# Building a graph's adjacency by adding scatters instead of by sorted pairs and block products

**Trace summary.** One profiled execution on the slowest core, in us unless ns is written; L12 is line 12 of the kernel. 1 busy time (PEld: TensorE's weight loads), 2 busy tenths in 40 slices (PEclk: granted clock), 3 DMA queues, 4 the chain that ended last, 5 costly groups with the idle time before them and its releaser, 6 DMA issues.

```text
span 3486.7 us, 46957 instructions
## 1 busy us (share of the span) xinstructions
PE 2558.9 (73%) x9072; PEld 1555.6 (45%) x9073; DVE 1795.5 (51%) x4455; ACT 984.4 (28%) x2847; POOL 2048.1 (59%) x1919
## 2 busy tenths in 40 slices
PE   5556556556777777689999999999666656654994
PEld 4444444433444444434444444444444444432773
DVE  5333333368787887700478000111655555656788
ACT  2111111112566665500000000000222222222995
POOL 4655566431888788845037665653455555553996
PEclk9999999988899998889999999999767777776997
DMA  3000000001444444455444444444355555553894
GB/s 111 3 3 3 3 3 3 20 2 46 145 156 151 159 155 149 146 168 145 148 118 136 135 125 127 133 138 127 112 164 165 163 161 163 164 162 98 258 267 134
DMA packets 425668, 415.56 MB, mean 119 GB/s; under 512 B 85386, under 2 KB 411489, under 8 KB 424929
## 3 DMA queue, kind: packets, MB, share of 16 engines
q1 hardware_dynamic: 367681, 348.28, 31.9%
q0 software_dynamic: 57888, 66.23, 7.9%
HBM read 247.08 MB, written 167.17 MB: 119 GB/s over the span
## 4 chain that ended last, share of the span: by engine, by line
PE 42%; issue 18%; another core or an unknown queue 17%; SPq 11%; DVE 7%; DMA 2%; ACT 1%; DVEq 0%; ACTq 0%
PE psum L1006 22%; SPq L531 8%; PE psum L1126 6%; PE psum L1081 4%; PE psum L843 2%; PE psum L995 1%; PE psum L1072 1%; SPq L530 1%; DMA adjacency<-merged 1%; DVE digits L1577 1%; SPq L524 1%; PE psum L1048 1%; SPq L525 1%; PE psum L1003 1%
## 5 line engine op out<-in xcount | busy, mean ns | idle before, releaser
L698 POOL DMA_INDIRECT gath<-gat_rows,rec x416 | 399.6, 961 | 360.6 <-ACT digits L1342 169.9
L684 POOL DMA_INDIRECT rows_by_dst<-rec,place x392 | 386.6, 986 | 360.4 <-PE psum L1006 252.2
L921 PE MATMUL psum<-rhot,lw 128*128 128x256 f32 x1440 | 449.1, 454 | 179.5 <-DVE merged L1715 119.9
L642 POOL DMA_INDIRECT rows_by_pair<-rec,place x392 | 386.1, 985 | 279.8 <-DVE place L1489 163.6
L652 POOL DMA_INDIRECT rows_by_low_digit<-rec,place x392 | 414.5, 1057 | 227.7 <-issue 95.3
L1006 PE MATMUL psum<-a_t,acc 128*128 128x512 f32 x1200 | 527.5, 594 | 13.1 <-DMA a_t<-adjacency 13.1
L921 PEld LDWEIGHTS psum<-rhot,lw 128*128 128x128 f32 x1440 | 276.1, 218 | 352.6 <-issue 231.3
L1715 DVE SCALAR_TENSOR_TENSOR merged<-merged,same_of,psum 128x256 f32<-128x256 f32 x720 | 337.5, 479 | 121.5 <-DMA adjacency<-merged 62.9
L780 PE MATMUL psum<-table,ohhiT 32*128 32x16 f32 x784 | 202.0, 375 | 263.2 <-ACT table L1166 184.0
L1006 PEld LDWEIGHTS psum<-a_t,acc 128*128 128x128 f32 x1200 | 228.8, 191 | 284.5 <-issue 281.7
L1081 PE MATMUL psum<-x,acc 128*128 x832 | 297.1, 509 | 61.6 <-DVE acc L1941 43.0
(11 more groups left out here) (364 smaller groups left out, 3373.0 us busy)
## 6 DMA issues: line engine op xcount, KB each, us to landing
a_t<-adjacency SPq DMA_DIRECT2D x450, 256.0 KB
adjacency<-merged SPq DMA_DIRECT2D x721, 128.0 KB
gat_h_by_edge<-gath SPq DMA_DIRECT2D x104, 528.0 KB
gath<-gat_h_by_edge SPq DMA_DIRECT2D x104, 528.0 KB, 4.6
gath<-gat_rows,rec POOLq DMA_INDIRECT x416
rows_by_pair<-rec,place POOLq DMA_INDIRECT x392
rows_by_low_digit<-rec,place POOLq DMA_INDIRECT x392
rows_by_dst<-rec,place POOLq DMA_INDIRECT x392
```

Source lines behind the costliest of these rows:

```text
L642: pool.indirect_dma_start(out=rows_pair, in_=rec[:, c, :], out_offset=bass.IndirectOffsetOnAxis(ap=place[:, 0, c:c + 1], axis=0), in_offse ...
L684: pool.indirect_dma_start(out=rows_dst, in_=rec[:, c, :], out_offset=bass.IndirectOffsetOnAxis(ap=place[:, 0, c:c + 1], axis=0), in_offset ...
L698: pool.indirect_dma_start(out=gath[:, g % 4, c % 4, :], out_offset=None, in_=hh_dram, in_offset=bass.IndirectOffsetOnAxis(ap=rec_i[:, c, 0 ...
L921: pe.matmul(bank[j % 4][:, 0:SW], lw[:, p, j, :], rhot[:, p, j, :], start=True, stop=True).then_inc(s_bmm, 1)
```

**Old kernel.**

| What | Value |
|---|---|
| median of 3 runs | 3486.51 us (3481.17 to 3487.02) |
| the profiled execution | 3488.45 us, span 3486.7 us |
| PE busy | 2558.9 us (73%) |
| DVE busy | 1795.5 us (51%) |
| ACT busy | 984.4 us (28%) |
| POOL busy | 2048.1 us (59%) |
| granted TensorE clock, mean | 0.901 |
| DMA | 415.56 MB, 119 GB/s over the span |

**Reference program.**

```python
def reference(x, src, dst, edge_attr_3, edge_weight, ...):   # x 3125 x 256, 50000 edges, dst sorted
    # layer 0: three hops over one weighted graph
    H = x
    for i in range(3):
        Hn = segment_sum(H[src] * edge_weight[:, None], dst, num_segments=3125)
        H = (Hn @ Wn[i].T + bn[i]) + (H @ Ws[i].T + bs[i])
        if i != 2:
            H = elu(H)
    x = layernorm(x + H)
    # layer 1: attention over the edges (8 heads of 32), segment max and softmax by dst
    h = (x @ W.T).reshape(n, 8, 32)
    alpha = leaky_relu(h[src] . a_src + h[dst] . a_dst + relu(edge_attr @ edge_W.T + edge_b) . h[dst])
    out = segment_sum(h[src] * softmax_by_dst(alpha), dst) + bias
    return layernorm(x + out)
```

**Change tried.** The sort by pair and the block steps go. The adjacency becomes one row of cells, laid out tile by tile as the hops read it, cleared by 18 DMAs from ScalarE's queue. After the low-digit ranks, each group of 8 columns (1024 edges) is compared with itself: VectorE marks, for every edge, the edges of the group with the same cell, TensorE sums their weights, and the last edge of each set of equal ones keeps the total; the others are sent to spare cells. Then 8 indirect DMAs of 4-byte values add the totals to the cells, and the next group waits until they have landed. 70 scatters by low digit go ahead of the loop, one with each group, and the rest behind it with no pacing; the scatters by destination lose their pacing too. The digit ranks by destination move from hops 0 and 1 to hop 1 (counted from 0).

```diff
-        adj = dram("adjacency", [NBK + TRASH, P, SW])
+        adj = dram("adjacency", [CELLS, 1])
...
+            act.wait_ge(s_zero, 1)
+            for i in range(FILLS):
+                act.dma_start(adj[i * P * FILL:(i + 1) * P * FILL, :].rearrange("(p c) o -> p (c o)", p=P),
+                              zeros[:, :]).then_inc(s_zero, 16)
...
-            for g in range(GROUPS):
-                pool.wait_ge(s_pos, g + 1)
-                for c in range(g * U, g * U + U):
-                    pool.indirect_dma_start(
-                        out=rows_pair, in_=rec[:, c, :],
-                        out_offset=bass.IndirectOffsetOnAxis(ap=place[:, 0, c:c + 1], axis=0),
-                        in_offset=None).then_inc(s_scat, 16)
...
-            ahead = 2 * SEGS
-            for i in range(ahead):
+            for i in range(AHEAD):
                 by_low(i)
-            pool.wait_ge(s_lo, 9)
-            for t in range(STEPS):
-                if t >= 2:
-                    pool.wait_ge(s_bmm, U * t - U)
-                for j in range(RA, RA + RG):
-                    s = t * U + j
-                    nc.gpsimd.tensor_scalar(rhot[:, t % 2, j, :], iota_f[:, 0:SW], slo[:, s:s + 1], None,
-                                            ALU.is_equal).then_inc(s_r3, 1)
-                for i in range(ahead + ROUND_SCATTERS * t, min(ahead + ROUND_SCATTERS * (t + 1), EC)):
+            pool.wait_ge(s_zero, 1 + 16 * FILLS)
+            for t in range(GROUPS):
+                pool.wait_ge(s_left, 2 * t + 2)
+                pool.wait_ge(s_ptot, t + 1)
+                if t:
+                    pool.wait_ge(s_adj, 16 * U * t)
+                for c in range(t * U, t * U + U):
+                    pool.indirect_dma_start(
+                        out=adj, in_=total[:, c:c + 1],
+                        out_offset=bass.IndirectOffsetOnAxis(ap=place[:, 0, c:c + 1], axis=0),
+                        in_offset=None, compute_op=ALU.add).then_inc(s_adj, 16)
+                for i in range(AHEAD + PER_GROUP * t, min(AHEAD + PER_GROUP * (t + 1), EC)):
                     by_low(i)
-            for n, i in enumerate(range(ahead + ROUND_SCATTERS * STEPS, EC)):
-                pool.wait_ge(s_amm, BEATS[int(n * LOW_BEAT)])
+            for i in range(AHEAD + PER_GROUP * GROUPS, EC):
                 by_low(i)
...
-                        if n % BURST == 0:
-                            pool.wait_ge(s_amm, BEATS[DST_FROM + int(n * DST_BEAT)])
                         pool.indirect_dma_start(
                             out=rows_dst, in_=rec[:, c, :],
...
+            def key_rows(t, p, cold):
+                if not cold:
+                    pe.wait_ge(s_dup, U * t - U)
+                pe.wait_ge(s_kst, t + 1)
+                for j in range(U):
+                    i = pe.transpose(pair_rows(p)[:, j * P:(j + 1) * P], kst[:, p, j:j + 1].broadcast_to([P, P]), identf[:, :])
+                i.then_inc(s_row, 1)
+            def pair_sums(t, p, cold):
+                pe.wait_ge(s_dup, U * t + U)
+                if not cold:
+                    pe.wait_ge(s_ptot, t - 1)
+                for f in range(U):
+                    for j in range(f + 1):
+                        at = found_at(j) + (f - j) * P
+                        i = pe.matmul(pair_totals(p)[:, 3 * f:3 * f + 3], found[:, p, at:at + P],
+                                      w_parts[:, bass.ds(t * U + j, 1), :].rearrange("p c k -> p (c k)"),
+                                      start=j == 0, stop=j == f, skip_group_check=True)
+                i.then_inc(s_tot, 1)
...
+            def find_pairs(t, p, cold, last=False):
+                if not cold:
+                    dve.wait_ge(s_tot, t - 1)
+                    dve.wait_ge(s_left, 2 * t - 2)
+                dve.wait_ge(s_row, t + 1)
+                if not last:
+                    stage(t + 2, p)
                 for j in range(U):
+                    n = (U - j) * P
+                    v.scalar_tensor_tensor(out=found[:, p, found_at(j):found_at(j) + n], in0=pair_rows(p)[:, j * P:U * P],
+                                           scalar=key_f[:, bass.ds(t * U + j, 1)], in1=not_before[:, 0:n], op0=ALU.is_equal,
+                                           op1=ALU.mult, accum_out=left[:, p, j:j + 1]).then_inc(s_dup, 1)
+                dve.wait_ge(s_dup, U * t + U)
+                v.scalar_tensor_tensor(out=to_cell[:, p, :], in0=left[:, p, :], scalar=1.0, in1=cell[:, bass.ds(t * U, U)],
+                                       op0=ALU.is_equal, op1=ALU.mult).then_inc(s_left, 1)
+                dve.wait_ge(s_left, 2 * t + 1)
+                v.tensor_tensor(place[:, 0, bass.ds(t * U, U)], to_cell[:, p, :], spare_f[:, :], ALU.add).then_inc(s_left, 1)
+            def take_totals(t, p):
+                dve.wait_ge(s_tot, t + 1)
+                v.tensor_reduce(total[:, bass.ds(t * U, U)], pair_totals(p).rearrange("p (c k) -> p c k", k=3), X,
+                                ALU.add).then_inc(s_ptot, 1)
...
-                        t = a_t[:, q % NA, 0:width(g)]
-                        b = w * SG + 2 * g
-                        if g < NG - 1:
-                            sp.dma_start(t.rearrange("p (b c) -> p b c", b=2),
-                                         adj[b:b + 2, :, :].rearrange("b p c -> p b c")).then_inc(s_a[q % NA], 16)
-                        else:
-                            sp.dma_start(t, adj[b, :, 0:TAIL]).then_inc(s_a[q % NA], 16)
+                        sp.dma_start(a_t[:, q % NA, 0:width(g)], tile_of(g, w)).then_inc(s_a[q % NA], 16)
```

More of the change, by code:

```diff
@@ L39 @@
 HI = 32
[L40 to L58, removed]
+UP = 2 * U
+RUNG = 12
+LOW = 512
+LOW_BITS = 9
+TAILW = 64
+AHEAD = 70
+PER_GROUP = 1
+RANK_STEPS = {(1, 0): 20, (1, 1): 35 + 1 + 4, (1, 2): 30, (1, 3): 22}
+STARTS_AT, WORDS_AT = 34, 50
+PAD_STEP = 7
 FINAL = [(0, 9, 9), (9, 18, 18), (18, USED, 21)]
@@ L87 @@
 ROWS_STORED = 2 * (NG - 1)
-BEATS = [n * USED + w + 1 for n in range(HOPS * NG) for w in range(USED) if n % NG < NG - 1 or w % 4 == 0]
-assert (P - 1) * PAD_STEP + NS <= N
+WIDE = PADN * GC
+TAIL0 = (NG - 1) * WIDE
+SPARE0 = TAIL0 + PADN * TAILW + 4 * TAILW
+CELLS = 10038528
+FILLS = 18
+FILL = CELLS // (P * FILLS)
+FOUND = U * (U + 1) // 2 * P
+assert GC == LOW and TAIL <= TAILW and SPARE0 + P * U <= CELLS and P * FILLS * FILL == CELLS and CELLS < 1 << 24
+assert GROUPS % 2 == 1 and PADN * (PADN + 1) + PADN < 1 << 24
+assert (P - 1) * PAD_STEP + NCD <= N
 assert USED <= 1 << WBITS and 4 * WBITS <= 24
@@ L224, in build @@
         work = ExitStack()
[L225 to L238, removed]
+        src_i = sb("src_i", [P, EC], I32, work)
+        dst_i = sb("dst_i", [P, EC], I32, work)
+        w_in = sb("w_in", [P, EC], F32, work)
+        cut_i = sb("cut_i", [P, EC], I32, work)
+        group_i = sb("group_i", [P, EC], I32, work)
+        iota_i = sb("iota_i", [P, NC], I32, work)
+        lane_i = sb("lane_i", [P, 1], I32, work)
+        spare_i = sb("spare_i", [P, U], I32, work)
+        tri = sb("tri", [P, P], F32, work)
+        triu = sb("triu", [P, P], F32, work)
+        x_in = sb("x_in", [P, USED, D], F32, work)
+        wraw = sb("wraw", [P, 2, D], F32, work)
+        a_cols = sb("a_cols", [P, 2, 2], F32, work)
+        b_cols = sb("b_cols", [P, 2, HOPS, 2], F32, work)
+        headmask = sb("headmask", [P, P // HD], F32, work)
+        a_blocks = sb("a_blocks", [P, 2, 2 * HEADS], F32, work)
+        ew4 = sb("ew4", [4, D], F32, work)
+        ew_parts = sb("ew_parts", [4, 3, D], BF16, work)
+        w_parts = sb("w_parts", [P, EC, 3], BF16, work)
+        cell = sb("cell", [P, EC], F32, work)
+        stride = sb("stride", [P, EC], F32, work)
+        key_f = sb("key_f", [P, EC + U], F32, work)
+        kst = sb("kst", [P, 2, U], F32, work)
+        spare_f = sb("spare_f", [P, U], F32, work)
+        not_before = sb("not_before", [P, U * P], BF16, work)
+        found = sb("found", [P, 2, FOUND], BF16, work)
+        left = sb("left", [P, 2, U], F32, work)
+        to_cell = sb("to_cell", [P, 2, U], F32, work)
+        total = sb("total", [P, EC], F32, work)
+        work.close()
         work.close()
@@ L458, in group_windows, with tile_of, pair_rows, pair_totals @@
             return range(GW * g, min(GW * g + GW, USED))
+        def tile_of(g, w):
+            wide = GC if g < NG - 1 else TAILW
+            at = g * WIDE + w * P * wide
+            return adj[at:at + P * wide, :].rearrange("(p c) o -> p (c o)", p=P)[:, 0:width(g)]
         quads = [(b, min(4, NB - b)) for b in range(0, NB, 4)]
+        def pair_rows(p):
+            return psum[:, (4 + 2 * p) * 512:(6 + 2 * p) * 512]
+        def pair_totals(p):
+            return bank[2 + p][:, 0:3 * U]
+        def found_at(j):
+            return sum(U - i for i in range(j)) * P
         def own_term(g, b):
             return digits[:, (2 * g + b) * GC:(2 * g + b + 1) * GC]
+        G_BANK = (0, 4, 4)
         ahead_x = [(w, min(2, USED - w)) for w in range(0, USED, 2)]
```

(186 more changed lines are left out.)

337 lines of the change are left out of this document (57 added, 280 removed).

**Estimate beforehand.** The add loop was taken to set the pace: begun near 235 us, 49 groups of 14 us make 686 us, so the hops start near 921 us; with 1989 us unchanged behind them, 2910 us, range 2810 to 3070.

**After the run.** Change in run time: +8.6%.

The kernel got slower: 3792.57 us (median of 8 runs, 3784.5 to 3796.84) against 3489.73 us, a ratio of 1.0864 with a 95% interval of 1.0847 to 1.0881. The profiled execution has a span of 3786.6 us, 299.9 us more than before.

The account below looks back on a forecast made before the run.

Parts of the forecast that it names:

- the dropped waits: In the hops: 850 us of GpSimd scatters fit in about 950; unpaced, they may slow loads a little, counted as nothing.
- The adds: Add loop before the hops: sets the pace, 49 groups in turn at 14 us each, 686 us in all.
- the last add to land: End of each add group: waiting for the last add, partly hidden, leaves 2.5 us exposed.
- the issue: GpSimd in the add loop: 0.98 us plus 0.30 us gap per scatter, 1.28 us; nine make 11.5 us.
- The slow side that the prediction named: Add loop: adding scatters drain at 3 us each, 27 us a group, 1323 us, kernel about 3547 us; chance of slower 0.04.
- The hops do wait for the whole adjacency: Start of the hops: they cannot start until the whole adjacency lies in memory, at 1498.0 us in the kernel before.
- the digit ranks did start at once: Front of the kernel: digit ranks start near 20 us, keep their 188 us and end near 210 us.
- VectorE's comparisons: Add loop: eight comparisons covering 4608 columns a group stay under 10 us, hidden.
- the 40 MB of clearing: Before the adds: clearing runs on DMA queues meanwhile and should be done when the adds begin near 235 us.
- attention kept its time: Behind the adjacency: hops and attention together take 1989 us and are not changed in kind.
- The front of the kernel: Everything before the hops: they start near 921 us instead of 1498, 577 us less.

**Why the prediction was wrong.**

The prediction was 2910 us (2810 to 3070), faster; measured were 3792.57 us, slower.

**Main cause: the hops, because the pacing of the scatters went.** The kernel before let each record scatter that runs in the hops wait for one of their products; the change dropped those waits, and GpSimd then issued one every 1.30 us (310 us for 239). That is faster than the core sustains: after 35 to 40 us TensorE's instructions and VectorE's signals came late and TensorE got one instruction per 1.40 us, a crawl at a sixth of its pace, which lasted 340 us and then again 510 us. The hops took 1684 us instead of 949. With the two waits deleted from the old kernel and nothing else changed, that kernel took 3986.58 us against 3492.84 us; with a 0.33 us memset behind each scatter of the hops and nothing else changed, the new kernel took 3173.12 us. The step that failed is the one that set the dropped waits at nothing: "unpaced, they may slow loads a little ... I count that as nothing". It priced the scatters by GpSimd's time, 850 us of about 950, and found that they fit. It gave the waits no worth of their own, and it looked for a cost in the loads' bandwidth, where it is not: the DMA engines were about a tenth busy in the crawl. What the runs showed in its place are the 734 us by which the hops grew.

The trace of the kernel before held the sign. From 736 to 772 us, beside its digit ranks, GpSimd issues 28 low-digit scatters with no pacing, and after some 16 of them (20 us) the other engines stall; a window and a wait of VectorE from there:

```profile
760.00:775.00 15.00, 3.55 (x8) 1.67 (x8) 3.09 (x6) 0.37 (x1) 9.08 (x10) 0.55 0.02 3
...
775.74 0.62 DVE L1577 TENSOR_TENSOR digits<-psum,digits 128x448 f32<-128x448 f32 x1 [11.44 <-remote]
```

VectorE, busy 12 to 14 of 15 us in the windows from 775 us on, was busy 3.09 us in this one, with the DMA engines 2% busy.

**The adds were mis-sized, by 161 us.** A group was priced at 14 us: nine scatters of 1.28 us and 2.5 us for the last add to land, 686 us in all. Measured, an adding scatter costs GpSimd 1.555 us and the gap of 0.30 us, 1.86 us, and 8 of those, 0.99 us for the plain one and 0.94 us of waiting behind it come to 16.8 us; with 23 us of waits for VectorE's totals the loop ran 847 us, from 224 to 1071 us. So the landing was overpriced and the issue underpriced: an adding scatter was taken at the price of a plain one. The slow side that the prediction named, 3 us per add, did not occur.

**What held.** The hops do wait for the whole adjacency and for nothing before it; the digit ranks did start at once and the adds began at 224 us (forecast 235). That this came so near is partly luck: two of the seven groups of digit ranks took 30 and 46 us instead of some 16, beside 70 scatters without pacing. VectorE's comparisons stayed hidden, done at 604 us while the adds ran to 1068; the 40 MB of clearing was over by about 130 us, when the DMA traffic falls from 235 to 3 GB/s; attention kept its time (1032 us after 1039). The front of the kernel gained 427 us where 577 were forecast.

**With the crawl taken out, the forecast is still 263 us short** (3173 us with the memset of 0.33 us, against 2910): some 150 us are the front, which the adds make longer; some 78 us the hops (1069 to 2096 us, with a wait for the last low-digit scatters near 1450 us); and some 39 us what follows them, as the scatters by destination end 43 us after the hops instead of 40 us ahead of them. The forecast's own numbers left the sort little room, 850 us of GpSimd in about 950; at the 1.48 us per scatter of that run its 665 scatters take 984 us (an estimate).

**What stays open.** Which resource is overrun isn't shown. The runs point at a cost per DMA, since with scatters by destination of 64 rows instead of 128 the kernel took 3770.3 us and crawled the same; and what is late is signals too, since VectorE's wait for its own last result went up to 2.94 us. The Trainium skill (DMA: Bandwidth & Descriptors, "Why a DMA increments its semaphore by 16 and not by 1") states that a DMA issued by GpSimd posts its completion from all 16 engines whatever its shape. That agrees with the run of 64 rows, but no run here parts these signals from other costs of issuing a DMA. Every run on record has a span and a clock from the profiler, so no run shows either whether the recording itself has a part in the delay.

**What to carry to other kernels.**

A wait that looks like mere ordering may be a rate limit: before a pacing is dropped, look how fast the paced thing goes without it, and what the other engines do then; a short stretch of it may already stand in the trace of the kernel before. A stretch in which engines idle on "issue" or "remote" (waits for which the trace names no engine), evenly, with the DMA engines nearly idle, asks for a look at how many DMAs GpSimd issues per microsecond. Where scatters must run beside other work, a spacing of about 1.5 us brought no crawl here, and 1.3 us made the kernel 619 us slower than that. Making the scatters smaller did not help; moving the same rows with fewer DMAs was not tried.

**What the runs showed of the hardware that was not expected.**

- Indirect DMAs issued back to back, one per 1.30 us, slow TensorE to about a sixth of its pace, and VectorE's waits for its own results to some 3 us, after some 28 of them (36 us) in the hops and after some 16 (20 us) beside the digit ranks of the kernel before; at 1.40 us per scatter the engines still drag, at 1.48 us they don't.
- The delay builds up and drains, and in each stretch the crawl ends about 1.40 us times the number of scatters after the first of them started, as if each took 1.40 us of something (worked out from the starts in the traces). In the changed kernel 274 from 1070.1 us on give 1453.7 us, and full pace is back at 1453.8 us; 392 from 1783.9 us on give 2332.7 us, against 2332.5 us; in the kernel before, 28 from 736.1 us on give 775.3 us, against 775.7 us; with 64 rows per scatter, 392 from 1780.9 us on give 2329.7 us, against 2326.9 us.
- The 70 scatters back to back near the start of the changed kernel (68 to 158 us) slowed the digit ranks: VectorE was busy 3.6 of 15 us from 100 to 115 us and 3.9 of 15 us from 145 to 160 us, when the clearing was over and the DMA engines 3% busy, and 13.1 of 15 us again from 175 us on.
- An adding scatter of 128 four-byte values takes GpSimd 1.555 us to issue, a plain one of 128 32-byte records 0.962 us, and one of 64 records 0.920 us: the price hangs on the operation and, for the plain one, hardly on the rows.
- TensorE's granted clock fell to 0.50 (1.2 GHz) in the crawl, where it was busy 7 of 20 us, and a pass then took 1.01 us instead of 0.59; that is a consequence, as 1.8 us of every 2.8 were idle.
